# Top-32 attention heads: flag handling in two branches, eighth values reduced per group, another order at block ends, and four short stages with other engines

## The chip, the cores and the metric

The kernel runs on one core of one Trainium2 chip. The metric is the device time of one execution in microseconds. The engines are named as in the profile: PE (matmul), PEld (its weight loads), DVE (VectorE), ACT (ScalarE), POOL (GpSimd), SP (SyncE, which only issues DMAs here).

## The reference, cut to what matters

The input is 8 images of 64 channels and 56 x 56 pixels. A deformable convolution comes first, then a two-layer transformer over the 3136 tokens of each image, then a small mixture of experts. The change lies in the two transformer layers:

```
q, kk, v = (proj(wq), proj(wk), proj(wv))            # 8 heads of 8 channels, 8 images: 64 heads a layer
scores = jnp.einsum('bhqd,bhkd->bhqk', q, kk) * scale # 3136 x 3136 for each head
vals, idx = jax.lax.top_k(scores, 32)
w = jax.nn.softmax(vals, axis=-1)
vg = jnp.take_along_axis(v[:, :, None, :, :], idx[..., None], axis=3)
out = jnp.einsum('bhqk,bhqkd->bhqd', w, vg)           # then out @ wo.T, added to q, layer norm
...
scores = xf @ wi.T                                    # feed forward: 64 scores a token
vals, idx = jax.lax.top_k(scores, 32)
out = jnp.einsum('mk,mkd->md', jax.nn.relu(vals), wf.T[idx])  # added to q, layer norm
```

So each query row keeps its 32 largest of 3136 scores, exactly, and the softmax runs over those alone.

## The kernel before, in words

Each layer runs `project`, `heads`, `attention_out`, a layer norm, `top_feed_forward` and a layer norm, one after the other. `heads` is nearly all of the time. It loops over 8 blocks of 8 heads, and `attend` is the code of one block. With two layers the block runs 16 times; a ninth call of `attend` with n = 0 works off what the last block left.

A head has 25 tiles of 128 query rows (the last has 64). For a tile PE computes the scores in four pieces (2, 2, 2 and 1 banks of 448 columns, `scores`). ACT copies each piece from PSUM to `S`, a ring of 8 tiles in SBUF (`keep`, L433). DVE takes the 8 largest of each of 28 chunks of 112 columns (`part_top`, L521) and, interleaved with the next tile's chunks, one step after every second chunk, finds the 32nd largest of the tile from these candidates (`candidates`: `lower` L540, `last` L543, four rounds of L548/L549/L553, and `doubt` L557). `few` holds three values a chunk and the 8 largest of the rest. The exact 32 could be missed only where a chunk holds its eighth value among them, or where too many lie among the lower ones, and `doubt` marks such rows in `VI`. POOL then writes a mask of what is below the 32nd value (`mask` L245, columns up to 2432), ACT the rest of it (L442). At the end of a block DVE makes the first part of the mask for the last EDGE = 4 tiles (L563).

The second half works on sets of four tiles, for keys by queries: PE computes the transposed scores (L339) and adds the masks to them (L348), ACT takes the exponential (`exps` L463/L466), PE multiplies by the values (L384). `works` is one list of score pieces and these value units, in a fixed ratio. PE and ACT both go through it in order over three pairs of PSUM banks: PE may be three works ahead of ACT. The sets 4 to 6 of a head are worked off under the next head's scores, those of a block's last head in the next block.

The marked rows are handled by group. Six groups of a head (`CHECKS`: five of four tiles, one of five) are each summed over partitions by a matmul (`flag`, three tiles after the group's last tile, two for the last group), read back by DVE (`collect` L572/L573, ahead of chunk 14 of that tile) and loaded into a register (`check` L579, ahead of chunk 24). DVE branches over the whole handling where nothing is marked. Where something is, it loads each tile's count (L582), and for a marked tile counts how many scores reach the 32nd value (`recount` L593 to L599). Only where these are more than 32 does it redo the tile from the scores (`search` L609 to L618). The first chunk behind the check frees the group's scores (`s_free`). ACT needs that, and the masks, before it overwrites the ring slot eight tiles later; PE needs it before a set's first unit.

POOL also splits each row's maximum into three bf16 parts (`shift_parts` L258 to L263, six operations a set). PE turns them (L319) and ACT puts them into `Q` (L448). At a block's end DVE, ACT, PE and POOL finish the last tiles, and all engines meet at a barrier before the next block.

The order on every engine is written out by hand; nothing plans it.

## Time and profile before

| what | us |
| --- | --- |
| median of 3 runs | 27915.87 (27902.57 to 27918.69) |
| profiled execution, its own time | 27903.66 |
| its span | 27901.9 |
| DVE / PE / ACT / POOL busy | 25206.7 / 24099.2 / 23366.7 / 21435.1 |
| heads, 16 blocks | 1726.7 to 13749.7 and 14560.7 to 26480 |

The span is that of the program's instructions. "Idle before" in a row of instruction groups is time in which the engine did nothing just ahead of them, and the name behind an arrow is what ended that time. "issue" means that the profile shows no wait that ended it: a branch, a register load or a wait whose releaser isn't recorded. Register and branch instructions are not shown as busy. Busy times of single instructions overlap each other: on DVE the next one starts before the last has ended.

### The profile page before, as it was taken

The page shows a single profiled execution, that of the slowest core. Times are in us where ns is not written, and L with a number is a line of the kernel's source. Part 1 is how long each engine was busy: PE and PEld are TensorE (multiplying, and loading weights), DVE is VectorE, ACT ScalarE, POOL GpSimd, SP SyncE. Part 2 cuts the span into 40 slices and gives each one's busy share as a digit, 9 for nine tenths or more (in the row PEclk, how much of TensorE's full clock was granted, in tenths as well). Part 3 has the DMA queues.
Part 4 walks back from the last instruction along what each step waited for, and adds up shares of the span by engine and source line. Part 5 has one row for each costly group of instructions (what it writes and reads, how often), then busy time and mean ns, then how long its engine had stood idle before and what let it go on. Part 6 is the DMA issues. An engine that isn't in the chain of part 4 may idle for free. (4 is left out here: it accounts for less than half of the span.)

```text
span 27901.9 us, 613843 instructions
## 1 busy us (share of the span) xinstructions
PE 24099.2 (86%) x191088; PEld 10911.1 (39%) x191089; DVE 25206.7 (90%) x142022; ACT 23366.7 (84%) x31097; POOL 21435.1 (77%) x8698
## 2 busy tenths in 40 slices
PE   6879898989889898888759889898889898989858
PEld 4634343434334343333334334343334343434322
DVE  7979999999999999999779999999999999999975
ACT  2269999989899899999639899999999999989923
POOL 0059898989889898888519889898889898979800
PEclk8989999999999999999969999999999999999979
DMA  1010000000000000000110000000000000000020
GB/s 54 16 71 7 7 7 6 7 7 6 6 7 7 6 7 7 6 7 7 34 59 7 6 7 6 7 7 7 6 7 7 7 7 6 7 7 6 7 71 36
DMA packets 125925, 385.98 MB, mean 14 GB/s; under 512 B 25012, under 2 KB 83396, under 8 KB 110088
## 3 DMA queue, kind: packets, MB, share of 16 engines
q1 hardware_dynamic: 119016, 323.80, 3.5%
q8 instruction: 1545, 25.31, 0.4%
q14 instruction: 2932, 24.02, 0.3%
q10 hardware_dynamic: 2432, 12.85, 0.1%
HBM read 207.58 MB, written 129.00 MB: 12 GB/s over the span
## 5 line engine op out<-in xcount | busy, mean ns | idle before, releaser
L245 POOL TENSOR_SCALAR Z<-S,M 128x2432 uint8<-128x2432 f32 (+1 forms) x3136 | 20128.0, 6426 | 2038.0 <-PE banks L348 1666.0
L521 DVE MAX8 C<-S 128x8 f32<-128x112 f32 x89600 | 19362.3, 284 | 1134.2 <-issue 557.4
L433 ACT COPY S<-banks 128x896 f32<-128x896 f32 (+1 forms) x12800 | 10291.6, 820 | 689.4 <-issue 479.0
L463 ACT ACTIVATE W<-banks 128x1024 f32<-128x1024 f32 (+1 forms) x9524 | 9777.5, 1027 | 665.2 <-PE banks L348 579.8
L339 PE MATMUL banks<-Q,K 99*128 99x512 bf16 (+2 forms) x22550 | 6210.1, 359 | 1379.3 <-ACT W L463 724.4
L301 PE MATMUL banks<-K,Q 96*128 96x448 bf16 x22400 | 6357.9, 360 | 952.3 <-ACT W L463 417.6
L384 PE MATMUL banks<-W,V 128*32 128x512 f32 (+1 forms) x45100 | 6438.5, 550 | 113.0 <-ACT W L466 78.1
L348 PEld LDWEIGHTS banks<-NEG,Z 128*128 128x128 fp8e4 x61142 | 4118.6, 98 | 1864.6 <-issue 46.3
L348 PE MATMUL banks<-NEG,Z 128*128 128x128 bf16 (+1 forms) x61142 | 4764.4, 218 | 0.0
L339 PEld LDWEIGHTS banks<-Q,K 99*128 99x128 bf16 (+1 forms) x22550 | 1610.1, 98 | 5906.0 <-ACT S L433 2460.3
L442 ACT ACTIVATE ZA<-S,M 128x704 bf16<-128x704 f32 (+1 forms) x3200 | 2880.7, 900 | 177.3 <-DVE M L553 177.3
L301 PEld LDWEIGHTS banks<-K,Q 96*128 96x128 bf16 x22400 | 1571.0, 98 | 3523.7 <-ACT S L433 1973.6
L548 DVE MAX8 M<-C 128x8 f32<-128x92 f32 x9600 | 2469.3, 257 | 1.7
L549 DVE MATCH_REPLACE8 C<-M,C 128x92 f32<-128x92 f32 x9600 | 2458.7, 256 | 0.6 <-issue 0.6
L384 PEld LDWEIGHTS banks<-W,V 128*32 128x32 f32 x45100 | 1107.3, 108 | 1851.5 <-issue 1535.2
L348 PE MATMUL banks<-NEG,ZA 128*128 128x128 bf16 (+2 forms) x19308 | 1655.9, 220 | 0.0
L348 PEld LDWEIGHTS banks<-NEG,ZA 128*128 128x128 bf16 (+1 forms) x19308 | 1371.5, 101 | 465.6 <-issue 31.5
L394 PE MATMUL banks<-O,c_fold 128*9 128x512 f32 (+1 forms) x1804 | 842.4, 549 | 203.5 <-ACT O L474 201.7
L540 DVE MAX8 C<-C 128x8 f32<-128x140 f32 (+1 forms) x3200 | 972.0, 304 | 1.6
L919 POOL MEMSET dc_tap<- 128x5600 f32 x14 | 66.7, 4767 | 1146.6 <-PE banks L942 1002.9
L557 DVE TENSOR_SCALAR VI<-C,M 128x1 f32<-128x1 f32 (+1 forms) x3200 | 870.5, 272 | 0.6
L549 DVE MATCH_VALUE_LOAD C<-M,C 128x8 f32 x9600 | 866.7, 90 | 1.6
(225 smaller groups left out, 14968.2 us busy)
## 6 DMA issues: line engine op xcount, KB each, us to landing
K<-k_parts SPq DMA_DIRECT2D x130, 147.0 KB
Q<-q_parts SPq DMA_DIRECT2D x130, 147.0 KB
q_parts<-pj_parts SPq DMA_DIRECT2D x24, 784.0 KB, 4.8
k_parts<-pj_parts SPq DMA_DIRECT2D x24, 784.0 KB, 8.7
V<-v_rows SPq DMA_DIRECT2D x130, 112.5 KB, 7.5
v_rows<-pj_vt SPq DMA_DIRECT2D x8, 1800.0 KB, 15.1
att<-OS SPq DMA_DIRECT2D x772, 18.0 KB
K<-k_parts SPq DMA_DIRECT2D x130, 98.0 KB
```

The lines of the kernel that those rows point to most:

```text
L245: pool.tensor_scalar(mask_at(tile)[0:rows, :].bitcast(U8), m.S[0:rows, slot(tile), 0:SPLIT], m.M8[0:rows, side(i), t, 31:32], None, ALU.is ...
L301: mm = pe.matmul(bank[pair(score_at[a]) + j][0:rows, 0:CW], m.Q[0:ZERO_TO, side(i), 128 * t:128 * t + rows], m.K[0:ZERO_TO, side(i), at:at ...
L339: pe.matmul(bank[b + x // per][0:rows, at:at + w], m.K[0:MAX_AT + 3, side(i), 128 * k:128 * k + rows], m.Q[0:MAX_AT + 3, side(i), QW * g:Q ...
L348: mm = pe.matmul(bank[b + x // per][0:rows, at:at + cols], mask_of(NT * i + t, k, rows), m.NEG[:, 0:cols], start=False, stop=(j == len(set ...
L384: mm = pe.matmul(psO[32 * (k % 4):32 * (k % 4) + 32, 0:w], m.V1[0:rows, side(i), k, :], m.W[0:rows, at, x // per, w * (x % per):w * (x % p ...
L433: act.copy(m.S[0:rows, slot(tile), at:at + CW * w].rearrange("p (a n) -> p a n", a=w), m.AB[0:rows, pair(score_at[a]):pair(score_at[a]) + ...
L442: act.activation(last_mask_at(tile)[0:rows, :], m.S[0:rows, slot(tile), SPLIT:TOK], ACT.Relu, bias=m.M8[0:rows, side(i), t, 31:32], scale= ...
L463: ins = act.activation(m.W[:, e % 4, 0:n_banks, :], m.AB[:, b:b + n_banks, :], ACT.Exp)
L521: ins = dve.max(m.C[0:rows, tile % 2, TOP_AT + k:RANKED:CHUNKS], m.S[0:rows, slot(tile), CHUNK * k:CHUNK * k + CHUNK])
L540: return dve.max(C[:, 0:8], C[:, LOW_AT:RANKED])
L548: steps.append(lambda r=r: chained(lambda: dve.max(top(r), few)))
L549: steps.append(lambda r=r: chained(lambda: dve.match_replace(few, top(r), few, LOW)))
```

## The change

In `attend`: the candidates of a tile lie in one of six homes, not two, and the homes and the columns of `M8`, `C8` and `VI` run upward or downward in turn, so that a group's tiles lie side by side and one reduction takes the eighth values of four tiles (`doubt`). `few` has 7 of the lower values, the eighth is the one that is compared. `collect` reads the flags' maximum alone, ahead of chunk 9; the flags matmul stands one piece earlier. The handling of marked rows is divided: `count_flagged` ahead of chunk 16 (a loop over the group's whole tiles with addresses from registers, the count in four quarters) and `check` ahead of chunk 26 (the searches). `shift_parts` has four operations, with the sign moved into the constant rows of `K`. EDGE is 2. At the block's end ACT copies the last sum before the last masks, and PE and ACT take the last set's shifts last.

Elsewhere: `heads` shares its memsets between POOL and DVE, with f32 views. `project` divides POOL's reordering copy into 14. `attention_out` reads the denominators once, inverts them on DVE and spreads them with matmuls into PSUM, where a transfer to memory and back did it. `top_feed_forward` moves the selection product to POOL (two operations) and the residual to PE (an identity matmul) and ACT (a copy).

The lines below are in this order: constants, DVE's part of `attend`, ACT's end of a block, `heads`, `attention_out`, `top_feed_forward`.

```diff
-EDGE = 4
+EDGE = 2
-FLAG_AT = [2] * 5 + [3]
-COLLECT_AT = [14] * 5 + [18]
-CHECK_AT = [24] * 5 + [26]
+FLAG_AT = [1] * 5 + [2]
+COLLECT_AT = [9] * 5 + [12]
+COUNT_AT = [16] * 5 + [19]
+CHECK_AT = [26] * 6
...
-                steps = [lambda: chained(lower), lambda: chained(last)]
+                steps = [lower]
...
+                if t == CHECKS[last][-1]:
+                    whole = [x for x in CHECKS[last] if tile_rows(x) == 128]
+                    doubts = doubt(i, whole[0], whole[-1], t == whole[-1])
+                    if t != whole[-1]:
+                        doubts += doubt(i, t, t, True)
+                return steps + [final] + doubts + ([] if by_pool(tile) else [mask])
...
+                return [lambda: chained(lambda: dve.tensor_reduce(m.C8[0:rows, lows:highs + 1], eighth, AX.X, ALU.max))] \
+                    + [lambda t=t: unseen(t) for t in range(first, end + 1)]
...
                 dve.wait_ge(flag_mm, done)
-                dve.tensor_copy(m.FI[32:33, at], flags[:, at]).then_inc(flag_in, 1)
                 dve.tensor_reduce(m.FI[32:33, 31:32], flags[:, at], AX.X, ALU.max).then_inc(flag_in, 1)
...
+            def count_flagged(i, g):
+                dve.wait_ge(flag_in, 1 * (len(CHECKS) * i + g + 1))
                 flagged = nc.vector.value_load(m.FI[32:33, 31:32], min_val=0, max_val=128)
+                whole = [t for t in CHECKS[g] if tile_rows(t) == 128]
                 with nc.vector.If(flagged > 0):
+                    at = checked_columns(g)
+                    dve.drain()
+                    dve.tensor_copy(m.FI[32:33, at], flags[:, at])
+                    dve.drain()
+                    dve.memset(m.NI[0:1, :], 0)
+                    dve.drain()
+                    with nc.vector.Fori(0, len(whole)) as r:
+                        recount(i, place(i, whole[0]) + r if upward(i, g) else place(i, whole[0]) - r, (slot(NT * i + whole[0]) + r) % RING, r, 128)
...
+            def check(i, g, flagged):
+                with nc.vector.If(flagged > 0):
+                    for k, t in enumerate(CHECKS[g]):
+                        if k or len(CHECKS[g]) <= 4:
+                            search_over(i, t, k)
...
+            def recount(i, column, at, k, rows):
+                n_t = nc.vector.value_load(m.FI[32:33, bass.ds(column, 1)], min_val=0, max_val=128)
+                with nc.vector.If(n_t > 0):
+                    limit = m.M8[0:rows, side(i), :, :].rearrange("p t n -> p (t n)")[:, bass.ds(column * 32 + 31, 1)]
+                    dve.drain()
+                    for p in range(4):
+                        dve.tensor_scalar(m.J[0:rows, :], scores_at(at, rows, TOK // 4 * p, TOK // 4), limit, None,
+                                          ALU.is_ge, ALU.add, accum_out=m.N[0:rows, 1 + p:2 + p])
+                        dve.drain()
+                    dve.tensor_reduce(m.N[0:rows, 0:1], m.N[0:rows, 1:5], AX.X, ALU.add)
...
+                    dve.tensor_copy(m.NI[0:1, bass.ds(k, 1)], m.N[0:1, 16:17])
+                    dve.drain()
+
+            def search_over(i, t, k):
+                most = nc.vector.value_load(m.NI[0:1, k:k + 1], min_val=0, max_val=TOK)
+                with nc.vector.If(most > TOPK):
+                    masks_made(dve, NT * i + t)
+                    search(i, t)
...
-            for tile in range(max(TILES - BEHIND, 0), TILES):
+            sums(len(sets) - 1)
+            for tile in range(max(TILES - BEHIND, 0), TILES - 1):
                 mask(tile)
-            sums(len(sets) - 1)
...
-                for g in range(PENDING, SETS):
+                for g in range(PENDING, SETS - 1):
                     shift_rows(n - 1, g)
+                mask(TILES - 1)
+                shift_rows(n - 1, SETS - 1)
...
-                for t in (m.V1, m.Q, m.K, m.Z, m.ZA, m.M8, m.VI, m.N):
-                    pool.memset(t[:], 0.0).then_inc(zeroed, 1)
+                for t in (m.V1[:], m.Q[:].bitcast(F32), m.K[:].bitcast(F32)):
+                    pool.memset(t, 0.0).then_inc(zeroed, 1)
...
-                dve.wait_ge(zeroed, 8)
-                dve.memset(m.K[MAX_AT:MAX_AT + 3, :, :], 1.0)
+                for t in (m.Z[:].bitcast(F32), m.ZA[:].bitcast(F32), m.M8[:], m.VI[:], m.N[:]):
+                    dve.memset(t, 0.0)
+                dve.wait_ge(zeroed, 3)
+                dve.memset(m.K[MAX_AT:MAX_AT + 3, :, :], -1.0)
...
+                sp.dma_start(den[rows_of(0), :], m.att[1:HEADS + 1, HD, 0:CW * PART]).then_inc(den_in, 16)
+                sp.dma_start(den[rows_of(1), 0:TOK - CW * PART], m.att[1:HEADS + 1, HD, CW * PART:TOK]).then_inc(den_in, 16)
                 for j in range(PAIRS):
+                    sp.dma_start(num[:, j, :], m.att[2 * NH * j + 1:2 * NH * j + 2 * NH + 1, 0:HD, :]).then_inc(num_in[j], 16)
...
+                    pe.matmul(spread_bank(k), own[rows_of(part), j, :], den[rows_of(part), CW * n:CW * n + CW],
+                              start=True, stop=True).then_inc(spread, 1)
...
-                    pe.matmul(out_bank(u), m.wf, at[:, u % 4, 0:tile_rows(u)], start=True, stop=True)\
+                    pe.matmul(out_bank(u), m.ident[:, :], toks(u), start=True, stop=False)
+                    pe.matmul(out_bank(u), m.wf, at[:, u % 4, 0:tile_rows(u)], start=False, stop=True)\
...
+                    pool.tensor_scalar(w[0:rows, u % 4, :], w[0:rows, u % 4, :], LOW / 2, None, ALU.is_lt).then_inc(marked, 1)
+                    pool.wait_ge(marked, u + 1)
+                    pool.tensor_tensor(w[0:rows, u % 4, :], w[0:rows, u % 4, :], s[0:rows, u % 4, :], ALU.mult)\
+                        .then_inc(chosen, 1)
```

## Rows read from the trace of the kernel before

**Rows 1.** The page's first part: busy time, share and instructions of each engine.
```profile
PE 24099.2 (86%) x191088; PEld 10911.1 (39%) x191089; DVE 25206.7 (90%) x142022; ACT 23366.7 (84%) x31097; POOL 21435.1 (77%) x8698
```
**Rows 2.** Windows from a block's first L521 to the next's: blocks 2 and 4.
```profile
core 0: us, PE busy (x) PEld busy (x) DVE busy (x) ACT busy (x) POOL busy (x), PEclk, DMA share, GB/s
3195.67:4659.97 1464.30, 1328.07 (x11009) 589.28 (x11008) 1381.16 (x8314) 1385.42 (x1818) 1326.27 (x540) 0.99 0.02 7
6155.70:7695.30 1539.60, 1343.06 (x11010) 596.35 (x11009) 1442.10 (x8384) 1387.88 (x1818) 1326.28 (x540) 0.96 0.02 6
```
**Rows 3.** ACT's waits in block 2, then in block 4: us, times, longest.
```profile
ACT W L463 <- PE banks L348: 32.1, 59, 0.9
ACT S L433 <- issue: 5.6, 2, 3.0
...
ACT S L433 <- issue: 73.8, 8, 37.1
```
**Rows 4.** Waits of the whole run, ACT's and DVE's.
```profile
ACT S L433 <- issue: 479.0, 78, 37.1
DVE C L521 <- issue: 557.4, 259, 4.8
DVE C L521 <- ACT S L433: 545.8, 469, 11.8
```
**Rows 5.** DVE's timeline (start, us): behind a check with nothing marked.
```profile
1776.53 1.17 DVE L521 MAX8 C<-S 128x8 f32<-128x112 f32 x6 [2.29 <-issue]
```
**Rows 6.** Timelines at a recount: of a group's first tile; of a fourth.
```profile
5666.37 3.48 DVE L593 TENSOR_SCALAR_CACHE_REDUCE J<-S,M 128x3136 uint8<-128x3136 f32 x1 [0.32 <-issue]
...
10252.84 3.48 DVE L593 TENSOR_SCALAR_CACHE_REDUCE J<-S,M 128x3136 uint8<-128x3136 f32 x1 [3.07 <-issue]
10257.32 0.27 DVE L599 TENSOR_REDUCE NI<-NT 1x1 int32<-1x128 f32 x1
10258.48 1.16 DVE L521 MAX8 C<-S 128x8 f32<-128x112 f32 x6 [0.89 <-issue]
10258.84 0.91 ACT L433 COPY S<-banks 128x896 f32<-128x896 f32 x1 [2.60 <-issue]
```
**Rows 7.** ACT's timeline behind a search.
```profile
9538.95 0.91 ACT L433 COPY S<-banks 128x896 f32<-128x896 f32 x1 [33.91 <-issue]
```
**Rows 8.** Groups by line, whole run: recounts and eighth values.
```profile
L593 DVE TENSOR_SCALAR_CACHE_REDUCE J<-S,M 128x3136 uint8<-128x3136 f32 x76 | 264.4, 3479 | 134.8 <-issue 134.3
L543 DVE TENSOR_REDUCE C<-C 128x1 f32<-128x28 f32 (+1 forms) x3200 | 574.9, 180 | 0.6
```
**Rows 9.** DVE's and ACT's timelines at the end of block 2.
```profile
4614.75 3.68 DVE L563 TENSOR_SCALAR Z<-S,M 128x2432 fp8e4<-128x2432 f32 x1
4629.40 1.49 DVE L563 TENSOR_SCALAR Z<-S,M 128x2432 fp8e4<-128x2432 f32 x1 [4.26 <-PE banks L348]
4643.64 0.56 ACT L474 COPY O<-banks 128x512 f32<-128x512 f32 x1
4649.28 0.14 DVE L573 TENSOR_REDUCE FI<-banks 1x1 int32<-1x5 f32 x1
```
**Rows 10.** Timelines of the memsets ahead of the first heads.
```profile
1691.25 20.36 POOL L676 MEMSET Z<- 128x24320 fp8e4 x1
1725.82 0.22 DVE L699 TENSOR_SCALAR NEG<-c_ident 128x128 bf16<-128x128 f32 x1
```
**Rows 11.** attention_out: DMA queues (packets, MB, share) of 13749 to 13856; DVE's timeline.
```profile
q1 hardware_dynamic: 2340, 14.47, 59.4%
q10 hardware_dynamic: 656, 6.42, 16.1%
...
13798.65 1.70 DVE L1667 TENSOR_TENSOR ao_num<-ao_num,ao_over 128x448 f32<-128x448 f32 x3 [14.67 <-DMA ao_over<-rec]
```
**Rows 12.** DVE's timeline in the feed forward: 299 us for 50 pairs.
```profile
14102.46 0.59 DVE L1806 SCALAR_TENSOR_TENSOR ff_w<-ff_w,ff_s 128x128 f32<-128x128 f32 x2
14103.28 0.67 DVE L1795 MAX8 ff_m<-ff_s 128x8 f32<-128x64 f32 x4
```

More of the change, by code:

```diff
@@ L111, in check_of, with upward, home, place @@
     return next(k for k, tiles in enumerate(CHECKS) if t in tiles)
+def upward(i, g):
+    return (i + g) % 2 == 0
+def home(i, t):
+    first = CHECKS[check_of(t)][0]
+    if i % 2 == 0:
+        return t - first if upward(i, check_of(t)) else 4 - (t - first)
+    return 1 + t - first if upward(i, check_of(t)) else 5 - (t - first)
+def place(i, t):
+    tiles = CHECKS[check_of(t)]
+    return t if upward(i, check_of(t)) else tiles[0] + tiles[-1] - t
+def set_place(i, g):
+    return min(place(i, t) for t in set_tiles(g))
+def checked_columns(k):
+    return slice(CHECKS[k][0], CHECKS[k][-1] + 1)
 def piece_of(k):
@@ L531, in candidates @@
                 rows = tile_rows(t)
[L532 to L533 removed]
+                C = m.C[0:rows, home(i, t), :]
+                few = C[:, 0:FEW + 7]
                 def top(r):
[L536 removed]
+                    return m.M8[0:rows, side(i), place(i, t), 8 * r:8 * r + 8]
                 def lower():
                     dve.wait_ge(tops, tile + 1)
[L540 to L545 removed]
+                    count[0] += 1
+                    dve.max(C[:, FEW:FEW + 8], C[:, FEW:RANKED]).then_inc(step, 1)
+                steps = [lower]
                 for r in range(4):
@@ L563, in mask @@
                     dve.tensor_scalar(mask_at(tile)[0:rows, :], m.S[0:rows, slot(tile), 0:SPLIT],
-                                      m.M8[0:rows, side(i), t, 31:32], None, ALU.is_lt, saturate=False).then_inc(z_dve, 1)
-                return steps + [final, doubt] + ([] if by_pool(tile) else [mask])
+                                      m.M8[0:rows, side(i), place(i, t), 31:32], None, ALU.is_lt, saturate=False).then_inc(z_dve, 1)
+                last = check_of(t)
+                doubts = []
@@ new lines, in candidates, with doubt, unseen @@
+                if t == CHECKS[last][-1]:
[4 more added lines that the diff above has]
+                return steps + [final] + doubts + ([] if by_pool(tile) else [mask])
+            def doubt(i, first, end, whole_check):
+                rows = tile_rows(end)
+                low, high = sorted((home(i, first), home(i, end)))
+                lows, highs = sorted((place(i, first), place(i, end)))
+                eighth = m.C[0:rows, low:high + 1, RANKED - CHUNKS:RANKED]
+                def unseen(t):
+                    at = slice(place(i, t), place(i, t) + 1)
+                    if t == first:
+                        dve.wait_ge(found, NT * i + end + 1)
+                        dve.wait_ge(step, count[0])
+                    ins = dve.tensor_scalar(m.VI[0:rows, at], m.C8[0:rows, at], m.C[0:rows, home(i, t), FEW + 7:FEW + 8],
+                                            m.M8[0:rows, side(i), at, 31:32].rearrange("p a b -> p (a b)"), ALU.max, ALU.is_gt)
+                    if t == end and whole_check:
+                        ins.then_inc(viol, 1)
+                return [lambda: chained(lambda: dve.tensor_reduce(m.C8[0:rows, lows:highs + 1], eighth, AX.X, ALU.max))] \
+                    + [lambda t=t: unseen(t) for t in range(first, end + 1)]
@@ L590, in recount @@
-            def recount(i, t):
-                rows = tile_rows(t)
-                dve.drain()
-                dve.tensor_scalar(m.J[0:rows, :], m.S[0:rows, slot(NT * i + t), :], m.M8[0:rows, side(i), t, 31:32], None,
-                                  ALU.is_ge, ALU.add, accum_out=m.N[0:rows, 0:1])
-                dve.drain()
-                for q in range(0, rows, 32):
-                    dve.transpose(m.NT[0:32, q:q + 32], m.N[q:q + 32, 0:32])
-                dve.drain()
-                dve.tensor_reduce(m.NI[0:1, 0:1], m.NT[0:1, 0:rows], AX.X, ALU.max)
-                dve.drain()
+                    at = checked_columns(g)
@@ new lines, in count_flagged @@
+                    dve.drain()
[5 more added lines that the diff above has]
+                        recount(i, place(i, whole[0]) + r if upward(i, g) else place(i, whole[0]) - r, (slot(NT * i + whole[0]) + r) % RING, r, 128)
+                    for t in CHECKS[g]:
+                        if tile_rows(t) < 128:
+                            recount(i, place(i, t), slot(NT * i + t), t - whole[0], tile_rows(t))
@@ new lines, in recount @@
+            def recount(i, column, at, k, rows):
[9 more added lines that the diff above has]
+                    dve.drain()
+                    for q in range(0, rows, 32):
+                        dve.transpose(m.NT[0:32, q:q + 32], m.N[q:q + 32, 0:32])
+                    dve.drain()
+                    dve.tensor_reduce(m.N[0:1, 16:17], m.NT[0:1, 0:rows], AX.X, ALU.max)
+                    dve.drain()
+                    dve.tensor_copy(m.NI[0:1, bass.ds(k, 1)], m.N[0:1, 16:17])
+                    dve.drain()
@@ L604, in search @@
                 S = m.S[0:rows, slot(NT * i + t), :]
-                M8 = m.M8[0:rows, side(i), t, :]
+                M8 = m.M8[0:rows, side(i), place(i, t), :]
                 dve.drain()
```

185 lines of the change are left out of this document (92 added, 93 removed).

## The prediction

> **What bounds the kernel now.** I read the shares of the engines first. DVE has the largest, 90%, over 86% for PE and 84% for ACT [rows 1], and a learner may stop there. I then compared two blocks of `heads`. Blocks 2 and 4 differ by 75.3 us, ACT's busy time by 2.5 us [rows 2]. ACT's waits ahead of its score copies (L433) that end with "issue" are 5.6 us in the one and 73.8 in the other [rows 3], 68.2 of the 75.3. So the length of a block is ACT's busy time, its short waits for PE (32.1 us, none over 0.9 [rows 3]; PE may be only three works ahead), the block's end, and these waits. They stand where ACT overwrites a ring slot whose group DVE has not yet let go, and DVE is late there only behind a group with marked rows. DVE itself waits 545.8 us for ACT's copies in 469 places [rows 4]: outside those groups it has time over. The 557.4 us that it idles at checks [rows 4], such as 2.29 us behind a check with nothing marked, where it jumps over the whole handling [rows 5], are therefore mostly covered by ACT, and taking them away gains little.
>
> The other base of the forecast: 78 waits of ACT, 479.0 us in the run [rows 4]. A few of them are searches, 33.91 us in the one shown [rows 7]; the L593 count is 76 recounts in some 71 groups [rows 8]. With five searches, 170 us, the others are about 309 us over 70, 4.4 each.
>
> **The marked groups.** The price now, of a fourth tile [rows 6]: 3.07 us ahead of the recount (the loads of the group's count and of each tile's, and the jumps over three tiles), the recount itself with its transposes and maximum, 4.75 us (from 10252.84 to 0.89 ahead of the next chunk's 10258.48), and those 0.89 behind it: 8.7 us. ACT waited 2.60 of it, so DVE's lead was 6.1 there; on average it is 9.0 less 4.4, 4.6 us. With a first tile the 3.07 is 0.32 [rows 6], so a tile that is passed over costs (3.07 - 0.32)/3 = 0.92.
>
> The new price has four additions.
> - Results are read in a second place: up to four more loads, each with a jump over a search, about 3 x 0.92 = 2.8; 1.0 if a short jump costs like the 0.32, at most 3.7. I take 2.8, the row of the same kind.
> - The loop. Each of four passes computes a column and a slot from a register, tests the count and jumps back. No row shows it. Below it is bounded by nearly nothing (0.2 in all), above by 1.25 a pass, half of a missed check's 2.29 [rows 5]. I take 0.6 a pass, nearer the 0.92 of a passed tile, since no tensor work is in it: 2.4.
> - The recount in quarters: 3.48 us for 3136 columns is 1.11 ns a column, 0.87 a quarter. With the accumulator's read and a drain I take 1.2, 4.8 for four against 3.6 now, then one reduction (0.27, as L599 [rows 6]) and one copy, each with a drain, 1.3 together with the addresses: +2.5, between 1.0 and 2.9.
> - The flags' copy, one memset and three drains: +0.5 (0.4 to 0.8).
> Sum +8.2, so 17 us for such a group; from 11.6 to 20.
>
> Against it stands lead. The checks' skipped code is shorter, the eighth values' reduction (180 ns busy, 3200 times [rows 8]; about 0.08 from start to start) falls to one in four, one of two reads of the flags goes. I give DVE 1.5 us more lead at the mean, between 0 and the 2.29 of a whole check. All that else these edits save DVE lies under its waits for ACT and counts nothing; if ACT did not pace, it would count (a rival below). Net 6.7 us x 71 groups = **+475** (low (2.6 - 1.5) x 71 = +80; high 10.9 x 71 = +775). It breaks even with all gains below at a group price of about 14 us.
>
> **More searches.** `few` had all eight of the best lower values, now seven. A row marked because its eighth lower value beats the 32nd found lacks one of its own, so its count exceeds 32 and it must be searched; before, it was exact if only eight lay there. A search adds 33.9 - 4.4 = 29.5 us of ACT's wait [rows 7, 4]. How many rows of that sort there are, the trace does not show: of 76 recounts most were harmless, by a chunk's eighth value or by this one. I take 2.7 more: **+80**, from none to five (+150).
>
> The Trainium skill, in "Runtime: NRT & Kernel Launch", section "Instruction fetch mechanics", says that a taken branch whose target is outside the two pages held (256 instructions each) has to fetch before it goes on. The 2.29 us behind a check bear it out in kind. By that rule a short backward jump stays within the pages, and the loop would cost only its register work, unless a page border lies inside it: the fourth rival.
>
> **The flags' matmul** stands one piece earlier on PE while the last mark of a group comes with or after the old time. Where PE arrives first it waits, and behind it in PE's queue stand the scores ACT needs. **+20**, from 0 to 60.
>
> **The block's end.** At the end of block 2 DVE's two masks inside the last four tiles take 3.68 us (beside POOL) and 1.49 after waiting 4.26 for PE [rows 9]: 9.4 us ahead of the last candidates, marks and the flags' reading at 4649.28. ACT's last sum is read out at 4643.64. With EDGE 2, two of the four masks go to POOL, and DVE reaches its last tile earlier. PE does not wait for the last shifts before the last flags matmul, and ACT copies the sum before masks it would have to wait for. I put the old end at 9.4 us of movable path, less what POOL's two masks bring late, which is what the next bound would be: 9 us a block (4 to 12), 16 blocks: **-150** (-64 to -190). The new recount is also on this path of a marked last group; that is in the 71.
>
> The Trainium skill, in "SBUF — State Buffer", section "Who interferes with whom", says that DVE and GpSimd share one pair of ports under an exclusive lock. The masks' 3.68 against 1.49 us [rows 9] agree with it. By it moving masks to POOL frees DVE of waiting and not POOL's ports.
>
> **shift_parts**: six to four small POOL operations a set, and the sign moved; POOL is busy 1326 of 1464 us [rows 2] and none of ACT's waits in rows 3 is for it: 0 (0 to -15).
>
> **heads' memsets**, twice: POOL needs 20.36 us for `Z` alone, and the last constant is made at 1725.82 [rows 10]. `Z` and what follows go to DVE as f32, beside POOL's. The stage of 47 us falls by about 20 (10 to 25): **-41**.
>
> **attention_out**, twice: 20.9 MB by queues of 14.47 and 6.42 MB in 104 us, and DVE stands up to 14.67 us for the spread denominators [rows 11]. The two denominator round trips and their broadcast, 7.3 MB, go. The rest, 13.6 MB, at the rate of the present start needs 40 to 50 us, DVE's work 28 x 2 x 0.57 (1.70 for three divisions, an addition taken as the same) and some 10 of reciprocals, 42 in all. With the first transfer ahead of it about 67 in place of 104: **-74** (-50 to -90).
>
> **top_feed_forward**, twice: choice and addition on DVE stand for 14103.28 - 14102.46 = 0.82 us per pair of tiles [rows 12], and DVE has no gaps there. 50 pairs a layer: **-80** (-75 to -82); POOL's two operations a tile (at most a few hundred ns each) fit into a pair's 6 us. **project**: 14 pieces for one copy, hidden: -5 (+10 to -15).
>
> **The sum**: 475 + 80 + 20 - 150 - 41 - 74 - 80 - 5 = +225 on the profiled execution's 27903.7, 28129. The median of the three runs lies 12 us above that execution, so about **28135 us**, +0.8%.
>
> **The rivals.**
> 1. *The marked path is cheap.* A jump over one tile's code costs 0.3 and register work hides behind the drains; the group price is near 11 us and the added 2 are eaten by the new lead. Marked groups then count 0 to +80, few more searches come, and the stages and the ends are left: 27915 less 350, plus 35: **27600**. For it: 0.32 at a first tile, which includes a load. Against it: 0.92 for each passed tile. Chance 0.25.
> 2. *DVE bounds after all.* Then its misses (557), three in four reductions (2400 x 0.08 = 190) and the stages and block ends (-350) all count: **26820**. For it only the 90%; against it 545.8 us of waits for ACT and rows 2 and 3. Chance 0.02.
> 3. *Many searches.* The seventh-value rule sends fifteen or more rows to a search: +440 for 80, **28500**. Against it: five in 76 so far. Chance 0.08.
> 4. *The loop's jumps fetch anew*, 2.2 us for a group: +155, **28290**. For it: 2.29 behind a check. Against: the loop is short. Chance 0.10.
> 5. *It cancels*: a group price near 14. **27915**, chance 0.13.
> My forecast has 0.42.
>
> **How the numbers follow.** Runs of this kernel differ by 0.06%, but I count as no change all within 0.2%, 56 us. Faster: rivals 1 and 2, 0.27. Same: rival 5, 0.13. Slower: the rest, 0.60. The forecast alone spans 27980 to 28400. The range for all goes from 27600 (rival 1) to 28480, so that rival 2, half of rival 3 and the tail of rival 1 are out.
>
> **What would show it.** Right: ACT's "issue" waits ahead of its score copies grow from 479 to about 950 to 1050, in about as many places; the stretch with no chunks in a marked group is near 17 us, in two parts; more than five searches; a block without marks about 9 us shorter than 1464; ACT busy unchanged. attention_out near 67 us, a feed forward stage 40 shorter, the memsets 20. Wrong: if ACT's waits stay near 479, step "marked groups" failed and rival 1 holds; if a block without marks falls by far more than 12 us, ACT did not pace it.

## The result, and the profile after

The changed kernel takes 28400.85 us (median of 4 runs, 28391.95 to 28405.44) against 27911.11 before (4 runs). The ratio is 1.0175, 95% interval 1.0158 to 1.0193: 490 us slower, where 224 were forecast. The profiled execution has a span of 28403.6 us, 501.7 more than that of before.

The page's first part, as in [rows 1], shows nothing of it but idle time:

```profile
PE 24398.7 (86%) x191600; PEld 10989.1 (39%) x191601; DVE 25179.8 (89%) x139410; ACT 23453.0 (83%) x31297; POOL 21397.8 (75%) x7432
```

DVE does 2612 instructions less, and its busy time falls by 27 us, in a kernel that is 490 us slower. The windows of blocks 2 and 4 (the same columns as [rows 2]) and ACT's waits in them (as [rows 3]):

```profile
3182.20:4657.50 1475.30, 1332.43 (x11009) 589.09 (x11009) 1373.92 (x8141) 1387.43 (x1818) 1314.31 (x430) 0.99 0.02 6
6176.90:7771.90 1595.00, 1348.30 (x11011) 594.90 (x11009) 1448.11 (x8299) 1389.65 (x1818) 1314.29 (x430) 0.95 0.02 6
...
ACT W L488 <- PE banks L372: 38.5, 70, 0.9
ACT S L458 <- issue: 19.9, 2, 10.1
...
ACT S L458 <- issue: 123.0, 8, 43.8
```

ACT's busy time in a block is the same to 2 us. Block 4, with eight marked groups that reach ACT, went from 1539.6 to 1595.0 us, and ACT's waits that end with "issue" in it from 73.8 to 123.0: 49.2 of the 55.4. Block 2 has only two such waits, and yet it is 11 us longer, since they now cost 10 us each.

The waits of the whole run (as [rows 4]), with the one of PE for the last marks of a group:

```profile
ACT S L458 <- issue: 970.6, 73, 43.9
...
DVE C L549 <- ACT S L458: 787.6, 1053, 16.3
ACT W L488 <- PE banks L372: 704.3, 1187, 2.9
DVE C L549 <- issue: 677.8, 821, 5.5
...
PE banks L333 <- DVE VI L607: 151.1, 116, 4.8
```

ACT's waits went from 479.0 in 78 places to 970.6 in 73, as forecast (950 to 1050). By group, five searches with 168 us of them became eight with 319 (39.9 us each for 33.7), and the groups without a search, 66 before and 67 after, went from 311 to 652. DVE waits 242 us more for ACT than before: it has even more time over outside the marked groups.

This is one simple marked group on DVE, to be read beside [rows 6] (the timeline; an idle time in brackets stands ahead of the instruction):

```profile
20003.65 1.03 DVE L659 TENSOR_SCALAR_CACHE_REDUCE J<-S,M 128x784 uint8 x1 [3.25 <-issue]
20004.60 0.08 DVE L659 DVE_READ_ACCUMULATOR J<-S,M 128x1 f32 x1
20004.89 1.03 DVE L659 TENSOR_SCALAR_CACHE_REDUCE J<-S,M 128x784 uint8 x1 [0.20 <-issue]
...
20010.04 0.14 DVE L669 CAST NI<-N 1x1 f32 x1 [0.16 <-issue]
20013.19 1.87 DVE L549 MAX8 C<-S 128x8 f32<-128x112 f32 x10 [3.00 <-issue]
20017.16 0.81 DVE L549 MAX8 C<-S 128x8 f32<-128x112 f32 x4 [2.11 <-issue]
```

The marked tile is the group's second. One pass of the loop lies in the 3.25 us ahead of its count and two in the 3.00 behind it (in the trace's list of DVE's register instructions a pass over an unmarked tile is 1.38 us, of which the load with its jump is 0.84, against 0.81 before). The count in quarters takes 6.5 us where the whole one took 4.75. The 2.11 us are the second place, at chunk 26, where DVE loads four results to find that none exceeds 32. Measured in the same way for all groups without a search (from the chunk ahead to the chunk behind, both places), the price is 9.5 us in 64 groups before and 16.4 in 65 groups after, with ACT's wait 4.6 and 10.0 us (the last group of a block, which has no chunk behind it, is left out).

attention_out is where a gain was forecast and a loss came. DVE's and PE's timelines in the middle of it, and the window of it:

```profile
14110.83 0.62 DVE L1755 TENSOR_TENSOR tail<-tail,banks 128x448 f32<-128x448 f32 x1 [2.43 <-PE banks L1795]
14111.37 0.61 DVE L1748 TENSOR_TENSOR ao_num<-ao_num,banks 128x448 f32<-128x448 f32 x1
14114.48 0.62 DVE L1755 TENSOR_TENSOR tail<-tail,banks 128x448 f32<-128x448 f32 x1 [2.50 <-PE banks L1795]
...
14112.51 1.86 PE L1795 MATMUL banks<-ao_num,c_wmat 128*128 128x448 f32 x2
14114.31 1.86 PE L1785 MATMUL banks<-ao_den,ao_own 64*128 64x448 f32 x2
14116.09 1.86 PE L1795 MATMUL banks<-ao_num,c_wmat 128*128 128x448 f32 x2
...
14050.00:14154.00 104.00, 94.74 (x108) 27.18 (x108) 37.82 (x58) 0.00 (x0) 0.00 (x0) 0.51 0.29 68
```

### The profile page after: what moved, and what is told of

It is laid out like the page before. It is cut to its first block and busy times, and to the rows that moved or that the text cites. A ratio compares the mean times of both kernels' runs of the same rounds, so it can differ in the third digit from the quotient of the medians.

```text
span 28403.6 us, 613199 instructions
## 1 busy us (share of the span) xinstructions
PE 24398.7 (86%) x191600; PEld 10989.1 (39%) x191601; DVE 25179.8 (89%) x139410; ACT 23453.0 (83%) x31297; POOL 21397.8 (75%) x7432
## 5 line engine op out<-in xcount | busy, mean ns | idle before, releaser
L549 DVE MAX8 C<-S 128x8 f32<-128x112 f32 x89600 | 18778.6, 267 | 1509.2 <-ACT S L458 787.6
L458 ACT COPY S<-banks 128x896 f32<-128x896 f32 (+1 forms) x12800 | 10274.6, 818 | 1230.6 <-issue 970.6
L325 PE MATMUL banks<-K,Q 96*128 96x448 bf16 x22400 | 6384.1, 361 | 1161.0 <-ACT S L458 507.7
L372 PEld LDWEIGHTS banks<-NEG,Z 128*128 128x128 fp8e4 x61142 | 4132.5, 98 | 1878.1 <-issue 70.5
L372 PE MATMUL banks<-NEG,Z 128*128 128x128 bf16 (+1 forms) x61142 | 4779.1, 219 | 0.0
L325 PEld LDWEIGHTS banks<-K,Q 96*128 96x128 bf16 x22400 | 1569.6, 99 | 3896.9 <-ACT S L458 2440.8
L574 DVE MAX8 M<-C 128x8 f32<-128x91 f32 x9600 | 2273.2, 237 | 1.6
L575 DVE MATCH_REPLACE8 C<-M,C 128x91 f32<-128x91 f32 x9600 | 2272.9, 237 | 0.0
L372 PE MATMUL banks<-NEG,ZA 128*128 128x128 bf16 (+2 forms) x19308 | 1658.2, 221 | 0.0
L372 PEld LDWEIGHTS banks<-NEG,ZA 128*128 128x128 bf16 (+1 forms) x19308 | 1373.9, 101 | 465.6 <-issue 31.7
L607 DVE TENSOR_SCALAR VI<-C,M 128x1 f32<-128x1 f32 (+1 forms) x3200 | 812.5, 255 | 9.5 <-DVE C L612 7.7
L1061 ACT ACTIVATE dc_d<-banks,c_omb 128x224 f32<-128x224 f32 x378 | 158.3, 448 | 735.5 <-PE banks L1010 734.0
```

Of the source, the lines that this page charges most:

```text
L325: mm = pe.matmul(bank[pair(score_at[a]) + j][0:rows, 0:CW], m.Q[0:ZERO_TO, side(i), 128 * t:128 * t + rows], m.K[0:ZERO_TO, side(i), at:at ...
L372: mm = pe.matmul(bank[b + x // per][0:rows, at:at + cols], mask_of(NT * i + t, k, rows), m.NEG[:, 0:cols], start=False, stop=(j == len(set ...
L458: act.copy(m.S[0:rows, slot(tile), at:at + CW * w].rearrange("p (a n) -> p a n", a=w), m.AB[0:rows, pair(score_at[a]):pair(score_at[a]) + ...
L549: ins = dve.max(m.C[0:rows, home(i, t), k:RANKED:CHUNKS], m.S[0:rows, slot(tile), CHUNK * k:CHUNK * k + CHUNK])
L574: steps.append(lambda r=r: chained(lambda: dve.max(top(r), few)))
L575: steps.append(lambda r=r: chained(lambda: dve.match_replace(few, top(r), few, LOW)))
```

## The experiments

Where no spread is given, a time is that of a single run. The kernel before ran from 27902 to 27931 us in all, so a difference of 30 us between two single runs is not safe by its total; what a row of the trace shows is given beside it.

**The prices of the whole.** The first experiment leaves the handling out of the kernel before.

```diff
             def check(i, g):
-                checked = CHECKS[g]
                 dve.wait_ge(flag_in, 2 * (len(CHECKS) * i + g + 1))
-                flagged = nc.vector.value_load(m.FI[32:33, 31:32], min_val=0, max_val=128)
-                with nc.vector.If(flagged > 0):
...
```

> The kernel before with the whole handling of marked rows left out (DVE reads the flags, but never branches, counts or searches; leaves work out, so a few rows keep a wrong choice). It takes away the 557 us of DVE's idle time at checks, the recounts and the searches at once. My theory (ACT paces, and only marked groups reach it): the time falls by ACT's 479 us of issue waits, to 27430, at least 27380. Rival (DVE bounds the heads): it falls by DVE's 557 and its some 400 us of recounts and searches as well, to 27000 or less.

It took 27304.99 us against 27913.42 for before on the same chip, 608 less. ACT's "issue" waits ahead of L433 are gone, and all blocks are 1455 to 1460 us. DVE now waits for ACT much longer than before (545.8 in [rows 4]):

```profile
DVE C L521 <- ACT S L433: 1055.3, 1595, 7.2
ACT W L463 <- PE banks L348: 534.5, 967, 3.1
```

So the heads are bound by ACT, and rival 2 of the prediction falls: with neither misses nor recounts nor searches on DVE the time is 300 us above the 27000 that I had allowed for a DVE bound. My number missed by 125 us all the same. From ACT's last copy of a block to its first of the next there are 28.3 us instead of 33.5 at the mean: the check at a block's end lies on the path, with what its jump costs, 16 times. The rest is 45 us of ACT's short waits.

The same was done to the changed kernel.

> The changed kernel with the whole handling of marked rows left out, counts and searches (leaves work out, so a few rows keep a wrong choice). Theory: the kernel before without it takes 27305; outside the handling the change gives -43 (memsets), -73 (feed forward), +56 (attention_out), about +130 (PE's waits for the last marks) and -7 to -8 at 16 block ends: 27200 to 27320. If it comes out clearly above 27350, something else in the heads grew that I have not named; clearly below 27150, the price of the new handling is more than ACT's waits show.

27186.6 us. So the new handling costs 28400.9 - 27186.6 = 1214 us and the old one 608: **+606 us** come from the handling, and all the rest of the change is worth 27305 - 27187 = **118 us**. That is the account on which the section on the prediction rests. It came 13 us below my range. In attend alone the rest brings only 53 us (two layers), though a block's end is shorter by 7.8 us (20.5 for 28.3), 125 in all. DVE's leaner path shows no gain of its own: in the first layer's heads DVE is busy 10915.6 us for 11020.2, and in the run it waits 1321.8 us for ACT's copies where it had waited 1055.3. What takes 69 us of the 125 back is in two rows of this kernel:

```profile
ACT W L488 <- PE banks L372: 603.8, 1079, 2.9
...
PE banks L333 <- DVE VI L607: 52.5, 112, 0.5
```

PE waits for the last group's marks in 112 heads of 128, half a microsecond each, and ACT's short waits stand at 603.8 for 534.5.

**The flags' matmul.** One piece later in the last group, first in the changed kernel, then in the one without handling.

```diff
-FLAG_AT = [1] * 5 + [2]
+FLAG_AT = [1] * 5 + [3]
```

> The changed kernel, only the last group's flags matmul stands one piece later again (3 instead of 2 in FLAG_AT). My theory: in the changed kernel PE reaches it before DVE has made the group's last mark, waits 1.18 us at the mean over 128 heads (151 us in all, 37 of them over 0.5 us) and ACT runs out of works behind it: its waits in the first two tiles of a head grew by some 200 us beside the marked groups. With the matmul a piece later PE's waits for the marks fall under 20 us, ACT's short waits for PE by 150 to 200, and the time to 28200 to 28250. Rival: those short waits of ACT come from the other order of marks and masks on DVE or from the masks on POOL; then PE's wait goes and the time stays within 40 us of 28400.

28292.85 us (28290.51 to 28293.76, 4 runs; 1.0135 of before, 1.0118 to 1.0152): 108 us less than the changed kernel, two thirds of what I expected. PE's wait falls from 151.1 to 46.5 and ACT's short waits (for L372 and L325) by 134; its "issue" waits grow from 970.6 to 1002.4. What is left of PE's wait:

```profile
PE banks L333 <- DVE VI L607: 46.5, 24, 4.8
```

Of the 151 us, 99 come with the handling, since the kernel without it shows 52.5. These 24 waits stay even with the matmul a piece later, and the next kernel, which has no handling, has none of them: DVE is late there behind a marked group.

> The changed kernel without the handling of marked rows (leaves work out) and with the last group's flags matmul one piece later. Without it this kernel shows PE's wait for the last marks in 112 of 128 heads, 0.47 us each, 52.5 us, and ACT's short waits ahead of the exponential at 604 us against 535 in the kernel before without handling. Theory: the earlier flags matmul is the whole of that: the wait goes, ACT's waits fall to 530 to 550, the time from 27187 to about 27120. Rival: they come from POOL's masks or the other order on DVE; then the time stays within 20 us of 27187.

27132.89 us, 54 less, of which 43 are in attend. PE's wait is gone, and ACT's waits for L372 are 563.9: 40 of the 69 us come from the place of the matmul. The other 29 have no cause that I showed. So the matmul's place costs about 50 us without the handling and 108 with it (116 in attend).

**The loop, and PE's clock.** Two edits in one kernel, in stages that don't touch.

```diff
-                    with nc.vector.Fori(0, len(whole)) as r:
-                        recount(i, place(i, whole[0]) + r if upward(i, g) else place(i, whole[0]) - r, (slot(NT * i + whole[0]) + r) % RING, r, 128)
+                    for r in range(len(whole)):
+                        recount(i, place(i, whole[r]), slot(NT * i + whole[r]), r, 128)
...
+                def warm(times):
+                    for _ in range(times):
+                        pe.matmul(m.bank[3][:, 0:128], m.ident[:, :], m.ident[:, :], start=True, stop=True)
+                warm(60)
                 for k in range(AHEAD):
                     spreads(k)
+                warm(24)
```

> The changed kernel with two edits in different stages, each read in its own stage. (1) The loop over a group's whole tiles is written out, with fixed addresses; the quarters and the two places stay. My theory: the loop's register work costs about 0.5 us a pass, since a passed tile takes 1.38 us from pass to pass in the changed kernel's trace against 0.84 to 0.92 for a tile that is passed over before; a simple marked group then falls from 17.0 to about 15 us and ACT's waits ahead of its score copies that end with issue from 971 to about 820. Rival: the written-out code is longer to jump over, so the missed branches at checks with nothing marked come back, DVE's lead falls by about 1.3 us, and the waits fall by under 70. Second rival: the loop cost nothing but what any load costs, waits unchanged within 20. (2) In attention_out PE multiplies the identity with itself 60 times ahead of the first spreading matmuls and 24 times behind the first four. Theory: the stage's 131 us are PE's, at the low clock (0.51 granted) with four f32 passes of 0.9 us for each of 28 column blocks, 100 us; if the clock stays high through the wait for the transfers, the 28 take about 55 to 60 us and the stage 85 to 95. Rival: the clock falls whatever PE did ahead, or the 28 are bound by the handing back and forth between PE and DVE; then it stays at 131 (plus or minus 5).

(1) A group without a search costs 13.9 us for 16.4, and ACT's "issue" waits are 792.8 for 970.6: the loop is 2.6 us of a group. The rival had a share too: the jumps are longer, the block's end grew by 4.1 us (the marked and unmarked check are on its path) and PE waits 46 us more for marks, so attend got only 56 us shorter. (2) The stage fell from 128 to 93 us, within the range. The windows of PE show where:

```profile
14025.00:14030.00 5.00, 0.88 (x2) 0.00 (x0) 0.00 (x0) 0.00 (x0) 0.00 (x0) 0.50 1.01 284
...
14040.00:14045.00 5.00, 5.00 (x29) 5.00 (x28) 0.00 (x0) 0.00 (x0) 0.00 (x0) 0.58 1.07 251
14045.00:14050.00 5.00, 5.00 (x26) 3.03 (x26) 1.35 (x3) 0.00 (x0) 0.00 (x0) 1.00 0.98 218
...
14045.00:14096.00 51.00, 50.61 (x123) 17.42 (x122) 30.21 (x53) 0.00 (x0) 0.00 (x0) 1.00 0.21 46
```

The clock fell in the wait for the transfers in spite of the first 60 products, and rose in the 24 that stand right ahead of the stream; a column block then takes 1.89 us.

**The handling of before in the new kernel.** One place, written out, the count still in quarters; and in attention_out spreading matmuls of 8 columns.

```diff
+                    for t in checked:
+                        n_t = nc.vector.value_load(m.FI[32:33, place(i, t):place(i, t) + 1], min_val=0, max_val=128)
+                        with nc.vector.If(n_t > 0):
+                            recount(i, t)
...
-                    pe.matmul(spread_bank(k), own[rows_of(part), j, :], den[rows_of(part), CW * n:CW * n + CW],
+                    some = CW if k < AHEAD else 8
+                    pe.matmul(spread_bank(k)[:, 0:some], own[rows_of(part), j, :], den[rows_of(part), CW * n:CW * n + some],
```

> The changed kernel with two edits in different stages. (1) The marked handling is the one of before: both reads of the flags in collect, one check at chunk 24 (26), counts and searches in one place, tile by tile, written out. Only the count stays in quarters, for want of memory. My theory: a simple marked group costs 9.5 (before) + 1.8 for the quarters = 11.3 us in place of 17.0, DVE's lead is 1.3 us smaller as before; ACT's issue waits fall from 971 to 600 to 660, with 8 searches at about 33 us. Rival: what grew is the number of searches and marks, not the price of a group; then the waits stay above 850. (2) In attention_out all but the first four spreading matmuls have 8 columns instead of 448, so the division uses wrong denominators there (this leaves work out). If PE is the bound, the stage falls by about 24 x 1.6 = 38 to 50 us, to 80 to 93. If the bound is the handing back and forth between the engines, or the transfers, it stays above 115.

(1) ACT's waits are 612.7, as expected, though with nine searches (27 rounds of L670) and 85 recounts, for eight and 81 in the changed kernel; why this kernel marks more I have not looked into. A group without a search costs 10.7 us. The time is 28129.4, 271 less, of which 183 are in attend: the unmarked checks' jumps miss again (1.5 to 2.2 us at the mean by group, against 0.8 to 1.2 in the kernel before and 0.3 to 1.1 at each of the changed kernel's two places), and PE's wait for marks grew to 268 us. (2) The stage took 88 us in the first layer and 72 in the second. The first is within my range, which was made for the lower clock; in the second layer the clock stood at 0.95 from 26870 on, without any product put in for it. So PE is the bound of this stage, and both the columns that it streams and its clock set the time.

**Seven values for eight, and old marks.**

```diff
-                few = C[:, 0:FEW + 7]
+                few = C[:, 0:FEW + 8]
...
+                    if rows < 128:
+                        dve.memset(m.VI[rows:128, at], 0.0)
```

> The changed kernel with two small edits that count in different rows. (1) few takes eight lower values again, so the eighth can be found and struck out before it is compared, as in the kernel before. Theory: the change of seven for eight brought the added searches (8 for 5, 24 rounds of the search's replacement for 15) and two of the five added recounts; back with eight: 15 or 18 rounds, 75 or 76 recounts of whole tiles in place of 77, and ACT's issue waits fall from 971 by 3 x 28 = 60 to 100. Rival: the added searches come from the marks of the alternating columns; then 24 rounds stay. (2) The marks' rows 64 to 127 are set to zero ahead of the last tile's mark. Theory: this tile of 64 rows now takes the column that a full tile of another head used, and keeps that tile's marks in the upper rows; three of its four recounts (one before) come of that and go away. Rival: they are rows of its own; then four stay.

28320.7 us, 80 less; ACT's "issue" waits 841.9, 129 less (60 to 100 expected), and its short waits for PE 42 more. The counts, first of the changed kernel, then of this one, each with half of its instructions named by form:

```profile
L659 DVE TENSOR_SCALAR_CACHE_REDUCE J<-S,M x324: 1020/1029/1032, 3161.8 to 26645.0; 128x784 uint8 x154, 64x784 uint8<-64x784 f32 x8
```
```profile
L661 DVE TENSOR_SCALAR_CACHE_REDUCE J<-S,M x304: 1021/1029/1032, 3164.3 to 26561.2; 128x784 uint8 x150, 64x784 uint8<-64x784 f32 x2
```

By four quarters a tile the 81 recounts (77 whole tiles, 4 of 64 rows) are 76 again (75 and 1), and the search's rounds 15 for 24, that is 5 searches for 8. So the extra searches, forecast as 2.7, were three. One of the three was in a tile of 64 rows, so one of the three recounts there was no leftover; that the other two were is likely but not separated, since both edits are in one kernel. Note what eight gives up: in the kernel before, an eighth lower value that was found and struck out could not mark its row any more.

**A kernel that beats both.** Before's handling, candidates and flags, with the new block end, memsets, project and feed forward, and the new attention_out with products ahead of it.

```diff
-EDGE = 4
+EDGE = 2
...
-                for g in range(PENDING, SETS):
+                for g in range(PENDING, SETS - 1):
                     shifts(n - 1, g)
                 flag(n - 1, len(CHECKS) - 1)
+                shifts(n - 1, SETS - 1)
...
+                warm(95)
                 for k in range(AHEAD):
                     spreads(k)
```

> The kernel before with these parts of the change alone: EDGE = 2 and the new order at the block's end (the last shifts last on PE and ACT, ACT's last sum ahead of its last masks), the shared memsets, the new project and feed forward, and the new attention_out with 95 products of the identity on PE ahead of its first spreading matmul to hold the clock. Candidates, marks, flags and the handling are those of before. Expected: -43, -73, -9 x 16 = -143, and attention_out 12 to 18 us shorter each, -30: 27620, between 27580 and 27690. If the block's ends were shorter only because of the other candidates and marks, the 143 shrink to under 60 and the time is 27700 or more; ACT's issue waits stay near 479.

27724.01 us (5 runs; 0.9932 of before, 0.9918 to 0.9945). Attend got 136 us shorter, the end of a block 7.7 us, so the gain at the ends needs nothing of the new candidates. But attention_out took 131 us in both layers, and the time came 34 us above my range by that:

```profile
13680.00:13685.00 5.00, 5.00 (x40) 4.50 (x39) 2.71 (x1) 0.00 (x0) 0.00 (x0) 1.00 1.00 237
13685.00:13690.00 5.00, 0.79 (x3) 0.07 (x1) 0.00 (x0) 0.00 (x0) 0.00 (x0) 0.81 1.02 256
13690.00:13696.00 6.00, 0.38 (x1) 0.38 (x2) 3.92 (x4) 0.00 (x0) 0.00 (x0) 0.50 1.00 224
...
13740.00:13792.00 52.00, 51.82 (x61) 15.22 (x60) 17.52 (x31) 0.00 (x0) 0.00 (x0) 0.51 0.00 0
```

PE was at the higher level of its clock up to 13685, stood for 10 us (a reciprocal), fell to 0.50, and stayed there to the end although it was busy 51.82 of the last 52 us. Two more kernels place the products differently: 24 of them directly ahead of the stream, or 36 in PE's wait between the second and third spreading matmul.

> As the best kernel so far (before plus block ends, memsets, feed forward, new attention_out), but in attention_out PE's 95 identity products ahead of the first spreading matmul are gone, and 24 stand between the fourth spreading matmul and the first product with wo. Theory: products ahead of the wait for the denominators and values are lost, since the clock falls in the wait (granted 0.50 from 13690 on, and 0.50 to 0.51 to the end at 99% busy), while 24 dense small ones directly ahead of the stream raised it from 0.58 to 1.00 within 10 us in e1_unrolled and the same stream kept it. So the stage takes 91 to 96 us instead of 131, and the time is 27640 to 27665. Rival: in e1 it was the 60 ahead that made the later rise possible; then the stage stays at 125 to 140 and the time near 27740.

27662.14 us (27650.77 to 27668.30, 4 runs; 0.9911 of before, 0.9894 to 0.9927). The stage takes 92.6 and 93.2 us; the 60 that stood further ahead in the earlier kernel did nothing.

> As e8_warm24, but 36 identity products stand between the second and the third spreading matmul, where PE waits 8 to 10 us for a reciprocal anyway, and none after. Theory 1 (the clock holds over gaps of 1 to 2 us): the stream starts at the high clock without the 10 us of delay, and the stage is 83 to 88 us. Theory 2 (the gaps of 1.5 us and the first 448-column matmuls let it fall again): the stage is 120 to 135 us.

27687.78 us, spread over 27621.10 to 27714.58 in its 4 runs, wider than any other kernel here. The profiled one has both outcomes, 127.4 us in the first layer and 85.7 in the second, with the same code. The first two rows are PE's timeline at the start of the stream in the first layer, the third the same place in the second:

```profile
13699.29 1.02 PE L1709 MATMUL banks<-ao_den,ao_own 64*128 64x448 f32 x2 [1.81 <-DVE ao_den L1665]
13700.23 1.79 PE L1725 MATMUL banks<-ao_num,c_wmat 128*128 128x448 f32 x2
...
26399.80 1.02 PE L1725 MATMUL banks<-ao_num,c_wmat 128*128 128x448 f32 x2
...
13700.00:13791.00 91.00, 90.83 (x105) 25.99 (x104) 30.17 (x53) 0.00 (x0) 0.00 (x0) 0.51 0.20 47
26400.00:26449.00 49.00, 48.56 (x104) 15.34 (x103) 30.25 (x53) 0.00 (x0) 0.00 (x0) 1.00 0.36 83
```

Theory 1 and theory 2 both hold, once each. In both layers the 36 products had brought the clock to its higher level; in the first it fell at the stream's first products, behind a wait of 1.81 us, and in the second it held, behind one of 1.47 us. Whether the wait decides it, one case of each doesn't show. The kernel with 24 products directly ahead of the stream takes 7 us more than the better of these two, and it kept the higher clock in both layers of its profiled execution; its four runs lie within 18 us.

## Why the prediction was wrong, step by step

The direction, the mechanism of the marked groups and the row that would show it were right; the size was 224 us and is 490. Two terms of the sum failed: attention_out, where PE's work and clock stood at nothing, and the flags' matmul. By the terms:

| term | forecast | measured | from |
| --- | --- | --- | --- |
| marked groups and searches | +475 + 80 | +539 to +552 | with and without handling, less what the matmul's place adds to it |
| flags' matmul | +20 | +108 to +116 | changed kernel less the one with the matmul a piece later |
| block ends and the rest of attend | -150 | -96 to -107 | kernels without handling, the matmul at its old place |
| attention_out | -74 | +51 to +56 | end of attend to end of stage, both layers |
| feed forward | -80 | -73 | 298.7 to 262.0 us, twice |
| memsets | -41 | -43 | end of project to start of attend |
| project | -5 | -1 | stage |

The first three have two values, one from the times of whole runs and one from attend alone, both layers. (In the kernel before, the second layer's blocks end at 26542.2 us, not at the 26480 of the table ahead of the prediction.) With the matmul's share left in, the first is 1214 - 608 = 606.

- **attention_out**: the step that failed most, by 125 to 130 of the 266 us. I priced the transfers and DVE (42 us) and left PE out, although it got a second product for each column block. [rows 11] do not show PE. Its rows of the same stage in the kernel before, the group of its products and a window, would have:

```profile
L1694 PE MATMUL banks<-ao_num,c_wmat 128*128 128x448 f32 x56 | 31.0, 700 | 71.9 <-DVE ao_num L1667 71.7
13800.00:13853.00 53.00, 30.33 (x56) 12.09 (x54) 29.48 (x54) 0.00 (x0) 0.00 (x0) 0.74 0.72 159
```

  A pass took 0.70 us at a granted clock between the two levels, so four passes for each of 28 blocks are an estimated 78 us even at that clock. The changed kernel shows the lower level and 3.58 us a block, 100 in all, behind a start of some 30 us in which PE mostly waits for the transfers and the reciprocal. With 24 dense products ahead of it the stage takes 93 us instead of 128, so the lower clock is about 35 us of each layer. Even then the stage is only 8 us shorter than before, from the end of attend on (95.5 for 103.3), where 37 were forecast. The rule that would have helped is in the Trainium skill, "TensorE: Matmul & The Clock Gate", section "HAM oscillation — how this bites in real kernels", which describes an array that falls back to the lower clock in a wait for a transfer. The 0.50 behind PE's waits of 9.8 us and more here agrees, and the 51.82 busy of 52 us at 0.51 goes beyond it.
- **The flags' matmul**: mis-sized, about 108 for 20, with 0 to 60 as its range; that is 88 of the 266 us. I had no row for how late DVE makes the last mark, and the new marks come as five in a row behind the last tile's candidates. Half of the cost comes only with the handling: where DVE is late behind a marked group, PE waits for the last marks too, and I had given that path no part of the delay.
- **The marked groups**: right in size and in cause. Price 16.4 us (17), the loop 2.6 (2.4), the second place 2.0 to 2.4 (2.8), the quarters 1.8 (part of 2.5), the new lead 1.5 (1.5), three more searches (2.7), about 80 us together with the leftover marks (80), ACT's waits 971 (950 to 1050).
- **The block's end**: 7.8 us for 9 (and 8.9 in the changed kernel with its handling), 125 in all. Two masks on POOL and the new order of ACT's last sum and of the last shifts do it without the rest, as the combined kernel shows; which of them does, no run separates. The 29 us of ACT's short waits without a shown cause take back some of it.
- **Rivals**: none of the five came. The jumps of the loop did not fetch anew (each pass 1.38 us, so rival 4 falls), the searches were 8 and not 15, and 2 falls by the kernels without handling. The group price of 16.4 us is far from the 11 of rival 1 and above the 14 of rival 5.

In the total the range held (27600 to 28480), at its upper edge.

## What to carry to other kernels

Find the engine that paces, and price a change by what it does to the rare event that reaches that engine: here the 75 marked groups of 768, with the checks that find them, carried 1214 us, and a leaner common path on DVE, which does not pace, showed no gain. Then count the passes of every engine in a stage that is rebuilt, also of one that was idle there: here a transfer that was replaced by matmuls made PE the bound, at the lower clock behind its wait. If a stream must run at the full clock, look at the granted clock of its own window, and put dense small products directly ahead of it, not ahead of the wait.

## What the runs showed of the hardware that I had not expected

- A stream of f32 products of 448 columns that is at the lower clock can stay there although PE is hardly idle: 0.51 granted at 90.83 busy of 91 us, and 1.00 for the same code in the other layer. 24 dense products of 128 columns brought the clock from 0.50 to 1.00 each time that they stood right ahead (four stages of four).
- A jump over the handling is cheap or dear by its place in the code. The kernel before has 47 such checks in a block. Where nothing was marked, 17 of them took over 1.5 us from chunk to chunk in each of the 16 blocks and 30 never did, over code of much the same length: 247 checks of 683. In the changed kernel, where each place skips less code, there were 5 of 679; with before's handling put into it (and the count in quarters, which lengthens it) 578 of 677. The Trainium skill, "Runtime: NRT & Kernel Launch", section "Instruction fetch mechanics", says that a taken branch to code outside the window held has to wait for a fetch; a price that hangs on the place, and is rarer where less is skipped, agrees in kind. The loop's backward jumps, 0.2 us each, fit it too.
- DVE's count over 784 columns takes 1.03 us and over 3136 columns 3.48, so 0.21 us of an instruction do not depend on the columns, against the 0 that I had in the 0.87 for a quarter. From one quarter to the next it is 1.23 us, so the 1.2 that went into the sum was right.
